# Triangular solve: VectorE's chunks kept in PSUM, finished rows turned during the solve, low half of the inverse by a TensorE subtraction

**Profiler page.** One profiled execution on the slowest core, in us unless ns is written; L12 is line 12 of the kernel. 1 busy time (PEld: TensorE's weight loads), 2 busy tenths in 40 slices (PEclk: granted clock), 3 DMA queues, 4 the chain that ended last, 5 costly groups with the idle time before them and its releaser, 6 DMA issues. The chain is left out here.

```text
span 1301.3 us, 30775 instructions
## 1 busy us (share of the span) xinstructions
PE 825.2 (63%) x11018; PEld 609.5 (47%) x11018; DVE 898.3 (69%) x1914; ACT 563.0 (43%) x1070; POOL 487.5 (37%) x453
## 2 busy tenths in 40 slices
PE   3995660155653599948603467887787536889891
PEld 2554440144542356637502345555555525666670
DVE  6446769879987536543398658999989575555555
ACT  4564430066766743324503333434434513444443
POOL 0224438712000104225583022222222446777771
PEclk9996555579985599969856578999999557999996
DMA  7110000022210366520000020000000101111117
GB/s 205 55 64 17 0 1 0 0 94 81 101 50 25 139 217 228 179 71 0 1 0 0 20 110 1 0 0 0 0 1 0 50 17 29 52 51 52 51 52 204
DMA packets 63649, 72.19 MB, mean 55 GB/s; under 512 B 7192, under 2 KB 52272, under 8 KB 63072
## 3 DMA queue, kind: packets, MB, share of 16 engines
q1 hardware_dynamic: 59040, 61.98, 14.6%
q0 software_dynamic: 4544, 9.32, 2.5%
HBM read 43.36 MB, written 13.24 MB: 43 GB/s over the span
## 5 line engine op out<-in xcount | busy, mean ns | idle before, releaser
L1861 POOL TENSOR_TENSOR xes<-xes,xrs 128x1024 f32<-128x1024 f32 x33 | 62.7, 1901 | 191.7 <-DVE xrs L1946 191.7
L2278 ACT ACTIVATE fh<-ff 128x512 f32<-128x512 f32 x71 | 42.4, 597 | 105.2 <-PE ff L80 103.0
L2239 POOL DMA_INDIRECT ff_y<-fys,fto_row x71 | 76.7, 1080 | 25.6 <-issue 18.9
L1898 ACT ACTIVATE xpt<-xturned 128x1024 f16<-128x1024 f32 x32 | 32.8, 1024 | 121.9 <-PE xturned L2039 121.9
L2226 POOL DMA_INDIRECT fxg<-ff_rows,ffrom_row x71 | 69.2, 975 | 25.7 <-issue 20.7
L2437 DVE COPY fys<-ff 128x128 f32<-128x128 f32 x71 | 20.7, 291 | 72.3 <-PE ff L2528 72.3
L2039 PE MATMUL xturned<-ident,xes 128*128 128x128 f32 x256 | 36.9, 290 | 51.3 <-POOL xes L1861 51.2
L78 PE MATMUL ff<-fxb,expert_w 128*128 128x128 f16 x284 | 65.1, 229 | 0.0
L80 PE MATMUL ff<-fxb,expert_w 128*128 128x128 f16 x284 | 65.1, 229 | 0.0
L2512 PE MATMUL ff<-fone_hot,fb1h 128*128 x284 | 63.5, 224 | 1.0
L79 PE MATMUL ff<-fxb,expert_w 128*128 128x128 f16 x284 | 62.9, 221 | 0.0
(11 more groups left out here) (493 smaller groups left out, 3717.2 us busy)
## 6 DMA issues: line engine op xcount, KB each, us to landing
toep<-fir_rows SPq DMA_DIRECT2D x32, 646.0 KB, 3.9
expert_halves<-expert_half SPq DMA_DIRECT2D x8, 512.0 KB, 2.6
s_vb<-vb SPq DMA_DIRECT2D x16, 256.0 KB, 2.3
s_ak<-ak SPq DMA_DIRECT2D x16, 256.0 KB, 2.3
wide_ak<-arena SPq DMA_DIRECT2D x16, 256.0 KB, 2.3
expert_w<-expert_halves SPq DMA_DIRECT2D x4, 1024.0 KB, 8.9
arena<-ff_y SPq DMA_DIRECT2D x8, 512.0 KB, 7.2
x_tok<-in_x SPq DMA_DIRECT2D x4, 512.0 KB, 4.8
```

What stands on the lines that cost most here:

```text
L1861: nc.gpsimd.tensor_tensor(p, p, rs[:, k].unsqueeze(2).to_broadcast([P, XH, SKV]), ALU.mult).then_inc(p_ready, 1)
L2239: nc.gpsimd.indirect_dma_start(y_store.ap(), bass.IndirectOffsetOnAxis(to_row[:, b:b + 1], axis=0), ys[:, b % YBUF], None).then_inc(scatte ...
```

**Starting point.**

| | before |
|---|---|
| kernel time, median of 3 (lowest to highest) | 1302.78 us (1302.56 to 1303.23) |
| the profiled execution's own time | 1303.09 us |
| its span | 1301.3 us |
| VectorE busy | 898.3 us (69%) |
| TensorE matmul busy | 825.2 us (63%) |
| ScalarE busy | 563.0 us (43%) |
| GpSimd busy | 487.5 us (37%) |
| the 31 substitution steps on VectorE | from 197.04 to 255.44 us of the span |
| `delta_apply` issues its first transfer | at 263.34 us of the span |

**Computes.**

```python
kbc = rs(k * beta)                      # chunks of 32 tokens
M = jnp.where(strict_lower, jnp.einsum('bhncd,bhnmd->bhncm', kbc, kc), 0.0)
T = solve_triangular(eye + M, eye, lower=True, unit_diagonal=True)
u = T @ vc
w = T @ kbc
```

**Change tried.** The identity and the three chunks of VectorE are now in PSUM (banks 2 to 7, `t_ps`); GpSimd's chunk stays in SBUF (`t_u[:, :, 3]`) and GpSimd clears it itself. After every fourth step VectorE copies the four rows that are final to `t_u` in SBUF; TensorE turns them at once, as a float32 matmul with the identity as moving operand in place of a transpose, into bank 0 or 1. ScalarE evicts the high half; TensorE then adds minus the high half to the same bank (float16 matmul with a negative identity), and ScalarE evicts what is left as the low half. VectorE's eight subtractions are gone.

```diff
         nu = flat[:, TILES * H * C:].rearrange("p (s m) -> p s m", s=C)
         t_u = flat[:, 0:CT * C * C].rearrange("p (t c j) -> p t c j", c=CT, t=C)
         tmp = sb("fs_tmp", [P, CT * 256], F32)
-        bank = [ps(f"dl{n}") for n in range(8)]
+        minus_ident = sb("minus_ident16", [P, P], F16)
+        whole = ctx.enter_context(nc.psum_tensor("dl", [P, 8 * 512], F32))
+        bank = [whole[:, n * 512:n * 512 + 512] for n in range(8)]
+        t_ps = whole[:, 2 * 512:].rearrange("p (t c j) -> p t c j", c=CT - 1, j=C)
 
         pe_steps = sem("dl_pe_steps")
         betas, normed, scaled, vb_hi, qk_hi = sem("dl_betas"), sem("dl_normed"), sem("dl_scaled"), sem("dl_vb_hi"), sem("dl_qk_hi")
@@ -633,6 +636,8 @@
         masked, at_hi, at_stored = sem("dl_masked"), sem("dl_at_hi"), sem("dl_at_stored")
         ng_ready, nu_turned, nu_dve, nu_act = sem("dl_ng_ready"), sem("dl_nu_turned"), sem("dl_nu_dve"), sem("dl_nu_act")
         t_clear, t_one, sub_dve, sub_pool = sem("dl_t_clear"), sem("dl_t_one"), sem("dl_sub_dve"), sem("dl_sub_pool")
+        t_pool, t_stored = sem("dl_t_pool"), sem("dl_t_stored")
+        tt_rest = sem("dl_tt_rest")
         tt_turned, tt_hi, tt_lo = sem("dl_tt_turned"), sem("dl_tt_hi"), sem("dl_tt_lo")
         block = ctx.enter_context(nc.Block())
 
@@ -707,28 +712,27 @@
                     nc.vector.tensor_copy(nu[:, 4 * m:4 * m + 4, :], bank[m % 8][:].rearrange("p (s m) -> p s m", s=4)
                                           ).then_inc(nu_dve, 1)
 
-            dve.wait_ge(nu_turned, C // 4)
-            nc.vector.memset(t_u[:], 0.0).then_inc(t_clear, 1)
-            dve.wait_ge(t_clear, 1)
-            for c in range(CT):
-                ones = flat[:, c * C:c * C + (C - 1) * (CT * C + 1) + 1:CT * C + 1]
-                nc.vector.memset(ones, 1.0).then_inc(t_one, 1)
             dve.wait_ge(nu_dve, C // 8)
             dve.wait_ge(nu_act, C // 8)
-            dve.wait_ge(t_one, CT)
+            nc.vector.memset(whole[:, 2 * 512:], 0.0).then_inc(t_clear, 1)
+            dve.wait_ge(t_clear, 1)
+            for c in range(CT - 1):
+                first = 2 * 512 + c * C
+                ones = whole[:, first:first + (C - 1) * ((CT - 1) * C + 1) + 1:(CT - 1) * C + 1]
+                nc.vector.memset(ones, 1.0).then_inc(t_one, 1)
+            dve.wait_ge(t_one, CT - 1)
+
             for s in range(C - 1):
-                substitute(nc.vector, step, nu, t_u, tmp, s, 0, 3)
-            for m in range(C // 4):
-                dve.wait_ge(tt_hi, m + 1)
-                nc.vector.tensor_tensor(
-                    tt[:, :, 1, :].rearrange("p t (h n) -> p t h n", h=H)[:, :, :, 4 * m:4 * m + 4],
-                    bank[m % 8][:].rearrange("p (n t h) -> p t h n", n=4, h=H),
-                    tt[:, :, 0, :].rearrange("p t (h n) -> p t h n", h=H)[:, :, :, 4 * m:4 * m + 4],
-                    ALU.subtract).then_inc(tt_lo, 1)
+                substitute(nc.vector, step, nu, t_ps, tmp[:, 0:768], s, 0)
+                if s % 4 == 2:
+                    step.settle()
+                    nc.vector.tensor_copy(t_u[:, s - 2:s + 2, 0:CT - 1, :], t_ps[:, s - 2:s + 2]).then_inc(t_stored, 1)
 
         @block.gpsimd
         def _(pool):
             step = Chain(pool, sub_pool)
+            nc.gpsimd.tensor_scalar(minus_ident[:], g.ident[:], -1.0, None, ALU.mult).then_inc(t_pool, 1)
+            pool.wait_ge(t_pool, 1)
             pool.wait_ge(betas, 2)
             pool.sem_inc(at_stored, 2)
 
@@ -760,11 +764,16 @@
                     attn_low(t * 2 + k, k)
             for k in range(2):
                 attn_low(B - 2 + k, k)
+            pool.wait_ge(nu_turned, C // 4)
+            nc.gpsimd.memset(t_u[:, :, CT - 1, :], 0.0).then_inc(t_pool, 1)
+            pool.wait_ge(t_pool, 2)
+            first = (CT - 1) * C
+            nc.gpsimd.memset(flat[:, first:first + (C - 1) * (CT * C + 1) + 1:CT * C + 1], 1.0).then_inc(t_pool, 1)
+            pool.wait_ge(t_pool, 3)
             pool.wait_ge(nu_dve, C // 8)
             pool.wait_ge(nu_act, C // 8)
-            pool.wait_ge(t_one, CT)
             for s in range(C - 1):
-                substitute(nc.gpsimd, step, nu, t_u, tmp, s, 3, 4)
+                substitute(nc.gpsimd, step, nu, t_u[:, :, CT - 1:, :], tmp[:, 768:], s, CT - 1)
 
         @block.scalar
         def _(act):
@@ -801,10 +810,11 @@
                     nc.scalar.activation(nu[:, 4 * m:4 * m + 4, :], bank[m % 8][:].rearrange("p (s m) -> p s m", s=4),
                                          ACT.Copy).then_inc(nu_act, 1)
             for m in range(C // 4):
-                act.wait_ge(tt_turned, m + 1)
-                nc.scalar.activation(tt[:, :, 0, :].rearrange("p t (h n) -> p t h n", h=H)[:, :, :, 4 * m:4 * m + 4],
-                                     bank[m % 8][:].rearrange("p (n t h) -> p t h n", n=4, h=H),
-                                     ACT.Copy).then_inc(tt_hi, 1)
+                for a, ready, stored in ((0, tt_turned, tt_hi), (1, tt_rest, tt_lo)):
+                    act.wait_ge(ready, m + 1)
+                    nc.scalar.activation(
+                        tt[:, :, a, :].rearrange("p t (h n) -> p t h n", h=H)[:, :, :, 4 * m:4 * m + 4],
+                        bank[m % 2].rearrange("p (n t h) -> p t h n", n=4, h=H), ACT.Copy).then_inc(stored, 1)
 
         @block.tensor
         def _(pe):
@@ -849,25 +859,35 @@
                 for s in range(4):
                     last = nc.tensor.transpose(bank[m % 8][:, s * P:s * P + P], ng[:, :, 4 * m + s], g.ident[:])
                 last.then_inc(nu_turned, 1)
-            pe.wait_ge(sub_dve, 2 * (C - 1))
-            pe.wait_ge(sub_pool, 2 * (C - 1))
             for m in range(C // 4):
+                pe.wait_ge(t_stored, m + 1)
+                pe.wait_ge(sub_pool, 2 * (4 * m + 3))
+                if m >= 2:
+                    pe.wait_ge(tt_lo, m - 1)
                 for s in range(4):
-                    last = nc.tensor.transpose(bank[m % 8][:, s * P:s * P + P], t_u[:, 4 * m + s].rearrange("p c j -> p (c j)"), g.ident[:])
+                    last = nc.tensor.matmul(bank[m % 2][:, s * P:s * P + P],
+                                            t_u[:, 4 * m + s].rearrange("p c j -> p (c j)"), g.ident[:],
+                                            start=s == 0, stop=False, skip_group_check=True)
                 last.then_inc(tt_turned, 1)
-
-
-def substitute(engine, step, nu, t_u, tmp, s, c0, c1):
-
-    n, rows, cols = c1 - c0, C - 1 - s, s + 1
-    part = tmp[:, c0 * 256:c0 * 256 + n * rows * cols].rearrange("p (t c j) -> p t c j", c=n, t=rows)
-    factor = nu[:, s, :].rearrange("p (c t) -> p t c", c=CT)[:, s + 1:C, c0:c1]
+                pe.wait_ge(tt_hi, m + 1)
+                pe.wait_ge(t_pool, 1)
+                nc.tensor.matmul(
+                    bank[m % 2], minus_ident[:],
+                    tt[:, :, 0, :].rearrange("p t (h n) -> p n t h", h=H)[:, 4 * m:4 * m + 4],
+                    start=False, stop=True, skip_group_check=True).then_inc(tt_rest, 1)
+
+
+def substitute(engine, step, nu, t_rows, tmp, s, c0):
+
+    n, rows, cols = t_rows.shape[2], C - 1 - s, s + 1
+    part = tmp[:, 0:n * rows * cols].rearrange("p (t c j) -> p t c j", c=n, t=rows)
+    factor = nu[:, s, :].rearrange("p (c t) -> p t c", c=CT)[:, s + 1:C, c0:c0 + n]
     if s:
         step.settle()
     step(engine.tensor_tensor(part, factor.unsqueeze(3).to_broadcast([P, rows, n, cols]),
-                              t_u[:, s:s + 1, c0:c1, 0:cols].to_broadcast([P, rows, n, cols]), ALU.mult))
+                              t_rows[:, s:s + 1, :, 0:cols].to_broadcast([P, rows, n, cols]), ALU.mult))
     step.settle()
-    below = t_u[:, s + 1:C, c0:c1, 0:cols]
+    below = t_rows[:, s + 1:C, :, 0:cols]
     step(engine.tensor_tensor(below, below, part, ALU.add))
 
 
```

**Estimate beforehand.** VectorE was taken as this stage's bound. Savings of 12.2 (steps), 0.4 (memset) and 3.4 (tail), minus 4.6 us for copies, gave 11.4 us, less 1 us for unseen waits: 1292.4 us, range 1288 to 1299.

**Outcome.** The edit saved 1.0% of the run time.

The kernel took 1290.42 us (median of 4 runs, 1288.13 to 1292.01) against 1303.01 us for the kernel before (4 runs, 1302.56 to 1304.38): a ratio of 0.990, 95% interval 0.9888 to 0.9912, or 12.6 us less. The profiled execution took 1292.01 us, with a span of 1290.3 us.

What follows compares the result with a forecast made beforehand.

Steps and rivals of the forecast that it cites:

- Steps at the unstretched price: VectorE's 62 solve operations, each with one PSUM input, were to take 46.2 in place of 58.4 us, copies not counted.
- Eight copies: Added VectorE copies of 384 numbers in the solve, 0.55 us each, were to cost 4.6 us with gaps.
- GpSimd's 62 operations under 38 us: GpSimd's solve operations of at most 256 numbers, no longer held up, were to stay under 38 us, not the new bound.
- Memset a quarter smaller: The smaller memset was to save 0.4 us.
- Tail: Behind the solve, with one group of rows left to turn, 7.6 us were to become 4.2, saving 3.4 us.
- One us taken off for waits not seen: An allowance of 1 us, subtracted from the summed saving of 11.4 us, for waits the prediction could not see.
- The way to the slower side: Solve additions reading and writing the same PSUM banks run at half rate: 17.5 us more, kernel 1310 us; slower 0.09.

**Why the prediction was right.**

The forecast was 1292.4 us, range 1288 to 1299, faster. Measured were 1290.42 us against 1303.01 before. Below, the stage reaches from the first of the transposes that make `nu` to the first transfer of `delta_apply`, the steps from VectorE's first substitution operation to the end of its last one, and the tail from there to the first transfer. The stage took 65.02 us in place of 77.41, 12.39 less: 9.02 in the steps, 2.58 in the tail, 0.79 ahead of the first step.

**The main cause.** VectorE and GpSimd each run 62 dependent operations side by side, and with all operands in SBUF each stretches the other. A VectorE multiplication of 765 numbers took 1331 ns, and the GpSimd multiplication of 255 numbers beside it 1218 ns. With GpSimd's steps left out of the kernel before it took 957 ns, and with VectorE's chunks in PSUM and GpSimd at work beside it 952 ns, GpSimd's then 626 ns. The steps went from 58.40 to 49.38 us, seven added copies included. With the move to PSUM alone (all rows turned after the last step and the low halves made by VectorE, as before) the steps took 49.39 us and the stage 68.22 us, 9.2 us less than the 77.41 before. With the new tail alone (all chunks in SBUF, rows turned during the solve, low halves by the TensorE subtraction) the steps stayed at 58.43 us and the stage lost 3.2 us. So about three quarters of the stage's 12.4 us come from the solve and one quarter from the new tail. In that tail the subtraction on TensorE pays as well: with the changed kernel's low halves made by VectorE during the steps, the steps were 3.59 us longer, the tail 0.97 shorter and the stage 2.51 longer.

Which operand matters can be read from the multiplication. It writes SBUF in both kernels and only one of its two inputs moved to PSUM, and it is unstretched (952 ns). It is the second input from SBUF that made it meet GpSimd's, not the SBUF output. In the addition (962 ns) an input and the output moved together, so by itself it does not tell them apart. The Trainium skill, page "SBUF — State Buffer", section "Who interferes with whom", says the same: a VectorE instruction with two SBUF inputs contends with a GpSimd instruction that reads SBUF, one with at most one SBUF input outside the two-port modes does not. The traces agree. The same page of the Trainium skill, section "Summary: rules for kernel authors", says that the one issued second fully blocks until the first finishes. Here one GpSimd operation went with each VectorE operation, and the stretched multiplication of 1331 ns is shorter than the two unstretched ones in a row (952 + 626 = 1578 ns). So a part of them still overlapped, and the measured price is what counts.

**Step by step.**

- Steps at the unstretched price, forecast 46.2 us without the copies: 46.17 us with GpSimd idle. In the changed kernel seven copies, each 0.48 us from its start to the next operation's (198.68 to 199.16), leave 49.38 - 3.36 = 46.0 us. Right.
- Eight copies, forecast 4.6 us: an operation that does not wait for the copy starts 0.08 us before it ends, so seven cost 3.4 us and the last 0.6. Oversized by 0.6 us.
- GpSimd's 62 operations under 38 us once nothing holds it up: it ran from 193.37 to 229.89, 36.5 us, and then idled 21.2 us. Right.
- Memset a quarter smaller, forecast 0.4 us: it fell from 3.47 to 2.62 us, 0.85 less, and the steps began 0.79 us sooner, counted from the transposes ahead. Undersized by half.
- Tail, forecast 7.6 us down to 4.2, from the last addition or copy to the last half of `tt`: 4.48 us (246.37 to 250.85). The turn was sized right (2.08 us); the TensorE subtraction was not. From the first eviction's end to the second's start passed 1.11 us, where 0.7 was forecast.
- One us taken off for waits not seen: none came in the stage. The sum without it, 11.4 us, missed the stage's 12.39 by 1.0 us, most of it from the oversized copies and the undersized memset.
- The way to the slower side, an addition at half rate for reading and writing the same PSUM banks: 962 ns for 765 numbers excludes it.

**What the forecast left out** is the rest of the kernel. By the spans, the profiled execution of the changed kernel gained 11.0 us (1301.3 to 1290.3) where its stage gained 12.4. The cross-attention stage came 14.3 us earlier (its first GpSimd operation at 767.2 instead of 781.5 us) but took 232.1 us to its last one against 228.1. Windows of its first 50 us (length, busy us and count of operations of TensorE, of its weight loads, of VectorE, ScalarE and GpSimd, then the granted clock) in the changed kernel:

```profile
767.20:817.20 50.00, 40.73 (x415) 27.02 (x416) 39.95 (x47) 17.96 (x18) 13.30 (x7) 0.83 0.00 1
```

and in the kernel before:

```profile
781.50:831.50 50.00, 39.46 (x444) 27.55 (x445) 44.11 (x51) 20.66 (x21) 13.28 (x7) 0.93 0.00 1
```

The mean granted clock was 0.83 instead of 0.93, and TensorE finished 415 products in 50 us instead of 444. No edit touches this stage, and it took 228.1 to 228.3 us in four further kernels, each with a part of the change taken back or GpSimd's steps left out. The other three timed runs of the changed kernel were 1.5 to 3.9 us faster than the profiled one, which would fit a stage that was not slowed; they have no trace here, so that is argued and not shown.

**What to carry to other kernels.**

Where VectorE and GpSimd work side by side on two-input operations, compare the length of an operation with the same form at a moment when the other engine is idle, before dividing the work: here both lost about a quarter to a half of their speed. Keeping one VectorE input in PSUM removes the stretch for both, and an accumulation in place there costs no more than in SBUF (962 and 956 ns for 765 numbers). The division is then worth another look: no longer held up, GpSimd was through 15.9 us before VectorE here (229.89 and 245.77 us), and another division than three chunks to one was not tried. And turn, evict and split results group by group as they become final, on engines that would otherwise wait, even if each group's own chain gets longer.

**What the runs showed that was not expected.**

- The TensorE subtraction of 512 float16 columns took 1019 ns at a granted clock of 0.50 (the 1.2 GHz level). The float16 products of 512 columns at the start of the same kernel's cross attention (774.6 to 777.3 us) took 0.61 to 0.63 us, also at 0.50. So about 0.4 us of the subtraction is not the clock. It stands alone between two evictions, while those products follow one another, and its moving operand is a rearranged view of `tt`, read with a stride; whether either costs the rest was not tried.
- Stretches that no kernel edits differed by 1.7 to 4.0 us between kernels. The whole-kernel medians of the two kernels with only half of the change, and of the one with the subtraction moved back to VectorE, missed their expectations by 1.5 to 4.4 us, although every stage was within 0.5 us of its own. In the profiles a part of these misses lies in such stretches; the rest is not located. A change of a few us is better weighed in its stage than by the kernel's time.
